# Router logits with stationary router weights and the tokens in four column tiles

### What does this kernel compute?

```python
def _L0_ffn_ref(x, w_router, wg, wu, wd, sg, su, sd):
    E, TOPK, H, I, NSH = (8, 2, 256, 640, 2)
    xt = x.reshape(-1, h)
    logits = jnp.einsum('th,eh->te', xt.astype(jnp.float32), w_router.astype(jnp.float32))
    scores = jax.nn.sigmoid(logits)
    topk_w, topk_i = jax.lax.top_k(scores, TOPK)
    topk_w = topk_w / jnp.sum(topk_w, axis=-1, keepdims=True)
    ...
    expert_out = jnp.einsum('tei,ehi->teh', gate * up, wd)
    out = jnp.einsum('te,teh->th', comb, expert_out)
    ...
x = x + _L0_attn_ref(_L0_cond_ref(x, ...), ...)
x = x + _L0_ffn_ref(_L0_cond2_ref(x, ...), ...)
```

### Which lines change?

The router's weights, padded from 8 to 32 columns, become the stationary operand. The tokens are the moving one, in four groups that go to four column tiles of 32 columns of the array: group q holds tokens 32q to 32q+31 of both blocks of 128 tokens. The logits then lie in PSUM with experts on the partitions, in 32x32 blocks, and one VectorE transpose turns every block, so that tokens lie on the partitions again; the negation reads its output. TensorE's next write to the PSUM tile waits for the transpose.

```diff
--- before.py
+++ after.py
@@ -46,6 +46,7 @@
 RES = 4
 ROW = C + 4
 LIM = 30.0
+QUAD = 32
 EXP_LIM = float(np.exp(np.float32(LIM)))
 
 
@@ -130,6 +131,7 @@
     s_x1 = sem("x1")
     s_x2t = sem("x2t")
     s_lgt = sem("lgt")
+    s_lgr = sem("logits_by_row")
     s_xr = sem("xr")
     s_lg = sem("lg")
     s_gu_done = sem("gu_done")
@@ -196,7 +198,8 @@
     TG = sb("tanh_gate", [P, 2, T])
     TGG = sb("gate_times_tanh", [P, 2, T])
     WIN = sb("w_in", [P, 2, CC, C])
-    WR = sb("w_router", [P, CC, E])
+    WR = sb("w_router", [P, CC, QUAD])
+    LR = sb("logit_rows", [P, TB, QUAD])
     IDENT = sb("ident", [P, P])
     TRI = sb("tri", [P, P])
     ONES = sb("ones", [P, T])
@@ -302,7 +305,7 @@
     psGU = [flat[:, 0:3 * 512], flat[:, 3 * 512:6 * 512]]
     psA = flat[:, 6 * 512:6 * 512 + I]
     psX = flat[:, 6 * 512 + I:6 * 512 + I + C]
-    LOGC = TB * E
+    LOGC = TB * QUAD
     CUMC, TOTC = 64, 64 + TT * E
 
     block = ctx.enter_context(nc.Block())
@@ -751,9 +754,12 @@
 
         def neg_logits(n, n1):
             dve.wait_ge(s_lgt, n1)
+            if not first(n):
+                dve.wait_ge(s_lg, n)
+            v.transpose(LR[:, :, :].rearrange("p t e -> p (t e)"), psL[:, 0:LOGC]).then_inc(s_lgr, 1)
             dst = LG[:, 2 * n:2 * n + 2, :] if isinstance(n, int) else LG[:, bass.ds(2 * n, 2), :]
-            v.tensor_scalar(dst, psL[:, 0:LOGC].rearrange("p (t e) -> p t e", t=TB), -1.0, 88.0, ALU.mult,
-                            ALU.min).then_inc(s_lg, 1)
+            dve.wait_ge(s_lgr, n1)
+            v.tensor_scalar(dst, LR[:, :, 0:E], -1.0, 88.0, ALU.mult, ALU.min).then_inc(s_lg, 1)
 
         def shared_mul(m, c):
 
@@ -991,10 +997,11 @@
                                                X2T[:, cc, tt * P:(tt + 1) * P], IDENT[:, :])
             last.then_inc(s_x2t, 1)
             if not first(n):
-                pe.wait_ge(s_lg, n)
-            for tt in range(TB):
-                for cc in range(CC):
-                    last = mm(psL[:, tt * E:(tt + 1) * E], X2T[:, cc, tt * P:(tt + 1) * P], WR[:, cc, :],
+                pe.wait_ge(s_lgr, n)
+            quads = X2T[:, :, :].rearrange("p c (t q j) -> p c q t j", t=TB, q=P // QUAD)
+            for cc in range(CC):
+                for q in range(P // QUAD):
+                    last = mm(psL[q * QUAD:(q + 1) * QUAD, 0:LOGC], WR[:, cc, :], quads[:, cc, q, :, :],
                               start=(cc == 0), stop=(cc == CC - 1))
             last.then_inc(s_lgt, 1)
 
@@ -1174,7 +1181,7 @@
             np.broadcast_to(arr(cond_512).reshape(1, B * TD), (P, B * TD))], axis=1)),
         "winT": arr(arr(L0_attn_W_in).T),
         "wgateT": arr(arr(L0_attn_W_gate).T),
-        "wrT": arr(arr(L0_ffn_w_router).T),
+        "wrT": arr(np.pad(arr(L0_ffn_w_router).T, ((0, 0), (0, QUAD - E)))),
         "wall": arr(np.concatenate([weights(L0_ffn_wg, L0_ffn_wu, L0_ffn_wd),
                                     weights(L0_ffn_sg, L0_ffn_su, L0_ffn_sd)], axis=0)),
     }
```

### What did one profiled run look like?

How to read it: one execution, slowest core, us unless ns; L and a number is a source line. 1 busy time by engine, 2 the same in 40 slices (tenths; PEclk the granted TensorE clock), 3 DMA queues, 4 the chain that set the end, 5 groups by cost and what they waited for, 6 DMA issues and landing times.

```text
span 361.4 us, 4627 instructions
## 1 busy us (share of the span) xinstructions
PE 306.6 (85%) x1297; PEld 230.8 (64%) x1298; DVE 187.6 (52%) x428; ACT 127.3 (35%) x234; POOL 69.7 (19%) x82
## 2 busy tenths in 40 slices
PE   0060899898989998999789999999999999999980
PEld 0040778786877887788546677667766776677660
DVE  5989889988999899674011122212222222122220
ACT  6025656664665576121032121212121212121210
POOL 5814000000000000057301211221122112211221
PEclk9997599999998999999989999999999999999996
DMA  8999930000000003995310221122113211321121
GB/s 256 443 336 369 426 152 2 0 29 0 0 0 31 0 1 112 378 381 196 103 44 20 49 37 29 29 49 39 29 30 49 38 29 29 50 38 29 29 22 21
DMA packets 15355, 35.28 MB, mean 98 GB/s; under 512 B 1648, under 2 KB 13040, under 8 KB 14064
## 3 DMA queue, kind: packets, MB, share of 16 engines
q1 hardware_dynamic: 11120, 29.86, 23.1%
q0 software_dynamic: 4080, 5.15, 9.0%
q10 hardware_dynamic: 144, 0.14, 0.3%
HBM read 25.62 MB, written 9.52 MB: 97 GB/s over the span
## 4 chain that ended last, share of the span: by engine, by line
PE 49%; DVE 24%; issue 9%; POOL 8%; ACT 5%; DMA 3%; DVEq 0%; ACTq 0%; POOLq 0%
PE ps L1103 28%; PE ps L1119 13%; POOL slots L423 4%; DVE sb_weights L685 4%; DVE sb_weights L688 4%; PE ps L1112 3%; DVE sb_gate_times_tanh L761 2%; DVE sb_weights L697 2%; PE ps L1029 1%; ACT L491 1%; PE ps L1092 1%; DVE sb_weights L718 1%; DVE sb_weights L702 1%; ACT sb_z_first L493 1%; ACT sb_z_first L491 1%
## 5 line engine op out<-in xcount | busy, mean ns | idle before, releaser
L1103 PE MATMUL ps<-sb_weights,sb_slot_x_t 128*128 x276 | 104.5, 529 | 0.8 <-ACT sb_slot_x_t L621 0.8
L1103 PEld LDWEIGHTS ps<-sb_weights,sb_slot_x_t 128*128 128x128 f32 x276 | 51.3, 192 | 47.6 <-issue 46.4
L1018 PE MATMUL ps<-sb_x_t,sb_weights 128*128 128x256 f32 x320 | 72.9, 386 | 2.5 <-DVE sb_shared_act L767 2.4
L1018 PEld LDWEIGHTS ps<-sb_x_t,sb_weights 128*128 128x128 f32 x320 | 61.6, 194 | 12.1 <-DVE sb_shared_act L767 3.7
L940 DVE TENSOR_TENSOR sb_weights<-sb_weights,ps 128x640 f32<-128x640 f32 x23 | 18.9, 821 | 93.6 <-PE ps L1103 93.6
L432 POOL DMA_INDIRECT out<-sb_weights,sb_slot_token_idx x23 | 35.8, 1555 | 143.7 <-DVE sb_slot_token_idx L948 140.7
L1119 PE MATMUL ps<-sb_weights 128*128 x230 | 53.5, 380 | 0.9 <-ACT sb_weights L617 0.9
L1119 PEld LDWEIGHTS ps<-sb_weights 128*128 128x128 f32 x230 | 43.7, 190 | 7.0 <-issue 1.1
L1029 PE MATMUL ps<-sb_weights,sb_shared_act 128*128 128x256 f32 x160 | 38.7, 396 | 5.4 <-DVE sb_shared_act L767 5.4
L423 POOL DMA_INDIRECT slots<-sb_x_rows,sb_slot_idx x16 | 15.6, 977 | 128.4 <-DVE sb_slot_idx L909 123.8
L617 ACT COPY sb_weights<-ps 128x640 f32<-128x640 f32 x23 | 15.9, 692 | 69.5 <-PE ps L1112 69.5
(11 more groups left out here) (145 smaller groups left out, 264.9 us busy)
## 6 DMA issues: line engine op xcount, KB each, us to landing
sb_weights<-wall SPq DMA_DIRECT2D x10, 1920.0 KB, 15.6
slots<-sb_zero_row SPq DMA_DIRECT2D x1, 3120.0 KB, 25.9
sb_slot_rows<-slots SPq DMA_DIRECT2D x24, 130.0 KB, 2.1
out<-sb_base_rows SPq DMA_DIRECT2D x4, 256.0 KB, 2.1
sb_weights<-fT SPq DMA_DIRECT2D x1, 768.0 KB, 5.7
sb_weights<-xT SPq DMA_DIRECT2D x1, 768.0 KB, 7.2
out<-sb_weights,sb_slot_token_idx POOLq DMA_INDIRECT x23, 3.8
sb_weights<-fT SPq DMA_DIRECT2D x1, 256.0 KB, 3.6
```

What stands on the lines that cost most here:

```text
L1018: last = mm(PS[:, c % 4, g * T:(g + 1) * T], WE[:, E + j, a0:a0 + P], X2T[:, hc, :], start=(hc == 0), stop=(hc == CC - 1))
L1103: last = mm(psGU[p][:, b0:b0 + n], XST[:, p, hc, :], wflat[:, bass.ds(e * WCOLS + (hc * GU + b0), n)], start=(hc == 0), stop=(hc == CC - 1))
```

### How fast was the old version?

| what | value |
|---|---|
| median of the three timed runs | 366.72 us |
| span of the profiled execution | 361.4 us |
| TensorE busy | 306.6 us (85%) |
| TensorE weight loads busy | 230.8 us (64%) |
| VectorE busy | 187.6 us (52%) |
| ScalarE busy | 127.3 us (35%) |
| GpSimd busy | 69.7 us (19%) |
| chain that ended last, by engine | PE 49%, DVE 24%, issue 9%, POOL 8%, ACT 5%, DMA 3% |

### Faster or slower?

New time over old: 1.0055, so slower.

The changed kernel takes 364.98 us (median of 22 runs, 364.31 to 366.3) beside 363.37 us (median of 22 runs of the kernel before, 361.5 to 367.5): a ratio of 1.0055, 95% interval 1.004 to 1.0069. It is slower by 0.55%, which is 2.0 us of 363.4; the medians differ by 1.6 us. The median of three that stands ahead of the prediction, 366.72 us, lay high within the spread of the kernel before.

What follows compares the result with a forecast made beforehand. VectorE was taken to bound the first two batches and the end, TensorE's run the third. 0.8 us on VectorE plus 0.2 us on TensorE made 1.0 us on 366.72 us; with the median perhaps lower, 367.3 us, range 364.0 to 370.0 us.

Steps and rivals of the forecast that it cites:

- the turn: VectorE's 128x64 transpose out of PSUM with its semaphore handover: 0.27 us in each of three places, 0.8 us more.
- TensorE's part: Router logits in the middle batches and after the last batch: sixteen new records take 0.9 us, 0.2 us more in all.
- two places: The middle batches, and the router after the last batch where TensorE's logits hand over to VectorE: 0.1 us lost in each.
- The case that it named as the strongest against itself: Tiles overlap fully, weight loads hidden: both TensorE stretches fall to about 0.2 us, 1.2 us saved against 0.8 added, 366.3 us.
- In the third, TensorE's run hides it: In the third batch TensorE's run covers the VectorE transpose, so its 0.27 us is not counted there.

### Why the prediction came out as it did

The forecast was 367.3 us, no change beyond 1%, from a sum of 1.0 us more. The kernel became slower by 0.55% (ratio 1.0055, 1.004 to 1.0069; 364.98 us beside 363.37 us), so the side and the size class held, and the sum was half to two thirds of what was measured (2.0 us by the means, 1.6 us by the medians). The level of 367.3 us rested on 366.72 us, a median of three that lay 3.3 us above that of 22 runs. That 1.0 us came near to the measured distance is in part luck: the turn was taken 0.5 us too low and TensorE's part 0.6 us too high, which nearly cancel, and drops of the clock, for which the sum had no term, make most of the rest.

**Main cause.** The transpose stands on VectorE's own chain, once in each batch: from the kernel before to the changed one, both with TensorE's wait filled so that no clock drop follows it, the first two batches grew by 0.40 and 0.39 us and the router by 0.29 us; in the third batch the transpose costs 0.26 us. That is 1.34 us. The faster products gave back 0.43 us, at the last logits alone, and about 0.16 us was gained since a clock drop near 110 us, which both traces of the kernel before have, did not come in the changed one. That leaves 0.75 us; the traces show 0.80 us. The medians say 0.86 us (364.28 us against 363.42 us), but three of the twelve runs of the filled kernel before lie at 366.7 to 367.2 us and make the means equal (364.17 and 364.24 us), so the net rests on the traces. Run against run, with the tiles kept, taking the transpose away brought the kernel from 365.39 us (with the turn, and two extra products ahead of the logits that put TensorE's time back) to 364.01 us (means of twelve). The rest of the distance between the kernel before and the changed one are drops of TensorE's clock, of 0.44 us each where the traces have them, in a product that the change does not touch.

**TensorE's products: mis-sized.** The prediction priced sixteen records of 64 columns one after the other, 0.86 us, and booked a loss of 0.1 us in two places, 0.2 us in all. They took 0.43 us, half of what their columns take one after the other at 0.054 us each, so the four column tiles overlapped. The case that it named as the strongest against itself, full overlap at 0.22 us, was nearer on this term. The saving counts in one place only, the end of the last batch: with the tokens stationary again and the turn kept, the stretch up to the last logits took 32.23 us in place of 31.80 us.

**VectorE's turn: mechanism right, size low.** 0.27 us was taken for each of three turns, 0.8 us in all: 0.23 us for the size of the copy and a little for the handover. Four turns count, and they cost 1.34 us. The transpose itself took 0.22 us, as priced. The handover was the missing part: within the loop VectorE stood idle 0.16 us for its own semaphore, and the turn cost 0.40 us in all; in the unrolled third batch the step from transpose to negation took 0.26 us, near the 0.27 us of the forecast.

**"In the third, TensorE's run hides it": failed.** That was read from a trace of the kernel before in which the clock had dropped on the down projections (twelve records in 4.54 us, where other batches take 2.86 us) and had put TensorE on the chain. That drop came again in the second trace of the kernel before (with TensorE's later wait filled) and in none of the six traces of the other kernels. In the changed kernel the third turn is in the chain as well, 117.00 to 117.26 us.

**The step that was left out: the clock.** TensorE waits for VectorE ahead of the sixth shared gate-up. In the profiled run of the kernel before this wait was 1.76 us near 90 us; with both parts of the change, earlier TensorE and later VectorE, it was 2.46 us. Over the six traces of kernels in which this wait was not filled, 13 waits at this place lasted 1.90 to 2.48 us, and a stretch at 1.2 GHz followed 7 of them; it followed none of the shorter ones, of 1.76 us or less. So the length of the wait alone does not decide. One drop moved the marks behind it by 0.44 us, since the products behind the wait end late and ScalarE waits for them (the chain goes from TensorE to ScalarE at 100.44 us). Neither part alone is to blame: with the tiles and no turn two drops came, with the turn and the old products one came. With products of constants put into the wait (1.46 us in the trace), no drop came there, and the changed kernel took 364.28 us instead of 365.68 us on the same chip. The means differ by 1.2 us, with an interval of about 0.5 to 1.9 us, while the same filler gave the kernel before nothing clear of noise. So the drops cost time. How much of the distance they make is not fixed closely: between the traces of the changed kernel with and without these products the marks differ by 0.44 us, one drop, and the times of the runs by 1.2 to 1.4 us.

**Open.** The kernel before has runs at 366.9 to 368.0 us with a mean clock of 0.951 or 0.952, 16 of the 58 beside the experiments; with the filler it has them too, 3 of 12 at 366.7 to 367.2 us. The changed kernel never took over 366.3 us in 34 runs. The ratio of 1.0055 leaves three runs at 366.97 to 367.5 us out; with all 22 runs the means are 365.20 us and 363.77 us, 1.0039. No trace was taken of such a run, so where its clock falls stays open. Open too is a longer drop on the first expert's products (7.53 and 7.47 us in place of 6.13 to 6.26 us), seen in one of the two traces of the changed kernel and in the one with tiles, turn and two extra products ahead of the logits.

### What carries over to other kernels?

A product that becomes cheaper on an engine that then waits is worth only what it saves where that engine ends a stage: here one stage of four, 0.43 us. A small operation added to the engine that carries the chain costs its duration and the wait on its own semaphore, 0.40 us for 0.22 us of work in the loop and 0.26 us in unrolled code; keep the layout that needs no turn, or put other work between the two, which was not tried here. Before a change that makes TensorE wait longer, look at what runs right behind the wait, and at its clock. And compare the same stretch in several executions: which products fell under a drop differed from trace to trace, and a prediction that reads one trace takes its drops for the kernel's own.

### What did the runs show of the hardware?

- Sixteen fp32 records on four column tiles, each of 219 ns, ended within 0.43 us; their weight loads of 32 columns, 110 ns each by the median, spanned 0.27 us.
- A wait of an engine on its own last operation left it idle 0.16 us within a loop, where the wait is against a register's value, and about 0.04 us in unrolled code (117.22 to 117.26 us), where it is against a constant. That the register is the reason was not tried.
- The clock fell behind waits of about 2 us in some executions and not in others of the same kernel: the changed kernel's wait of 2.21 us near 126 us was followed by 2.52 us for eight records once, and 2.20 us by 1.99 us another time. Near 54 us a wait of 2.48 us was followed by none in both traces.
